# State space stage: transition powers as two 64x64 blocks, and TensorE's batches written out

## What was changed

Each 128x128 block-diagonal power is kept as two 64x64 blocks, side by side in rows 0 to 63 and 64 to 127 of a 64 column wide tile, and each product of `level`, the turning of the first power and the scan products are issued once for each block, on rows and columns 0 to 63 and 64 to 127 of TensorE. The copies of the powers are 64 instead of 128 columns wide; the scan's powers move from KM to a tile PT. The columns gathered beside the power stay as they were. TensorE's middle batches are written out, those of the other engines stay in a loop.

```diff
-GT_, OB_, PT1_ = range(3)
-KEPT = PT1_ + len(REACH)
+GT_, OB_ = range(2)
+KEPT = 2
+BLK = P // 2
+BC = BLK // N
...
-            W1 = sbuf(s0, "W1", [P, SLOT, 2 * P])
-            W2 = sbuf(s0, "W2", [P, SLOT, 2 * P])
+            W1 = sbuf(s0, "W1", [P, SLOT, P + BLK])
+            W2 = sbuf(s0, "W2", [P, SLOT, P + BLK])
...
+            blocks = [slice(BLK * y, BLK * (y + 1)) for y in range(P // BLK)]
...
-            def batches(eng, body):
+            def batches(eng, body, written_out=False):
 
                 body((0, 0), None)
-                with eng.Fori(0, (NB - 2) // 2) as i:
-                    body((2 * i + 1, 1), (2 * i, 0))
-                    body((2 * i + 2, 0), (2 * i + 1, 1))
+                if written_out:
+                    for b in range(1, NB - 1):
+                        body((b, b % 2), (b - 1, 1 - b % 2))
+                else:
+                    with eng.Fori(0, (NB - 2) // 2) as i:
+                        body((2 * i + 1, 1), (2 * i, 0))
+                        body((2 * i + 2, 0), (2 * i + 1, 1))
...
-                                nc.vector.tensor_copy(dst[:, :, P:2 * P], src[:, :, o:o + P]).then_inc(w1r[h], 1)
+                                nc.vector.tensor_copy(dst[:, :, P:P + BLK], src[:, :, o:o + BLK]).then_inc(w1r[h], 1)
...
-                                last = nc.scalar.copy(of_pair(KM[:, z], h)[:, :, PT1_ + l - LEVELS + 1], src[:, :, o:o + P])
+                                last = nc.scalar.copy(of_pair(PT[:, z], h)[:, :, l - LEVELS + 1], src[:, :, o:o + BLK])
                             if l <= LEVELS:
-                                last = nc.scalar.copy(dst[:, :, P:2 * P], src[:, :, o:o + P])
+                                last = nc.scalar.copy(dst[:, :, P:P + BLK], src[:, :, o:o + BLK])
...
-                                last = nc.tensor.matmul(scan(d)[:, j], KM[:, z, j, PT1_ + k], by_batch(hs[:, j:j + 1])[:, 0, :, 0:TPB - 1 - d],
-                                                        start=True, stop=True, skip_group_check=True)
+                                for r in blocks:
+                                    last = nc.tensor.matmul(scan(d)[r, j], PT[r, z, j, k], by_batch(hs[r, j:j + 1])[:, 0, :, 0:TPB - 1 - d],
+                                                            start=True, stop=True, skip_group_check=True)
...
                                 if l <= LEVELS:
-                                    nc.tensor.matmul(pair(0, h)[:, s % HS, 0:c + P], W2[:, s, P:2 * P], W1[:, s, P - c:2 * P], start=True, stop=True, skip_group_check=True)
-                                last = nc.tensor.matmul(pair(1, h)[:, s % HS, 0:c + P], W1[:, s, P:2 * P], W2[:, s, P - c:2 * P], start=True, stop=True, skip_group_check=True)
+                                    for r in blocks:
+                                        nc.tensor.matmul(pair(0, h)[r, s % HS, 0:c + BLK], W2[r, s, P:P + BLK], W1[r, s, P - c:P + BLK], start=True, stop=True, skip_group_check=True)
+                                for r in blocks:
+                                    last = nc.tensor.matmul(pair(1, h)[r, s % HS, 0:c + BLK], W1[r, s, P:P + BLK], W2[r, s, P - c:P + BLK], start=True, stop=True, skip_group_check=True)
...
-                                    last = nc.tensor.transpose(pair(1, h)[:, s % HS, 0:P], W1[:, s, P:2 * P], ident[:])
+                                    for r in blocks:
+                                        last = nc.tensor.matmul(pair(1, h)[r, s % HS, 0:BLK], W1[r, s, P:P + BLK], ident[r, r], start=True, stop=True, skip_group_check=True)
...
-                    batches(pe, body)
+                    batches(pe, body, written_out=True)
```

More of the change, by code:

```diff
@@ L806, in ssm @@
             KM = sbuf(s0, "KM", [P, 2, SLOT, KEPT, P])
+            PT = sbuf(s0, "PT", [P, 2, SLOT, len(REACH), BLK])
+            mask4 = sbuf(s0, "mask4", [P, BC])
             TB = sbuf(s0, "TB", [P, 2, SLOT, GC, P])
@@ L894, in _ @@
                                             pattern=[[N, GC]], channel_multiplier=-1).then_inc(mask_ready, 1)
+                    pool.wait_ge(mask_ready, 1)
+                    nc.gpsimd.tensor_tensor(mask4[:], mask[:, 0:BC], mask[:, BC:GC], op=ALU.add).then_inc(mask_ready, 1)
                     pool.wait_ge(t_steps, 1)
@@ L944, in _ @@
                     dve.wait_ge(ab_steps, 4)
-                    dve.wait_ge(mask_ready, 1)
+                    dve.wait_ge(mask_ready, 2)
                     def build(b):
@@ L953, in build @@
                         spread = mask[:].unsqueeze(1).broadcast_to([P, SLOT, GC])
-                        nc.vector.tensor_tensor(W1[:, :, P:2 * P].rearrange("p s (c n) -> p s c n", n=N),
-                                                vA[:, these, :].unsqueeze(2).broadcast_to([P, SLOT, GC, N]),
-                                                spread.unsqueeze(3).broadcast_to([P, SLOT, GC, N]), op=ALU.mult)
+                        nc.vector.tensor_tensor(W1[:, :, P:P + BLK].rearrange("p s (c n) -> p s c n", n=N),
+                                                vA[:, these, :].unsqueeze(2).broadcast_to([P, SLOT, BC, N]),
+                                                mask4[:].unsqueeze(1).unsqueeze(3).broadcast_to([P, SLOT, BC, N]), op=ALU.mult)
                         nc.vector.tensor_copy(W1[:, :, P - 1], ab[:, these])
@@ L1080, in body @@
                                 act.wait_ge(lv[h], LV * b + 1)
-                                nc.scalar.copy(of_pair(W2, h)[:, :, P:2 * P], pair(1, h)[:, :, 0:P]).then_inc(w2r[h], 1)
+                                nc.scalar.copy(of_pair(W2, h)[:, :, P:P + BLK], pair(1, h)[:, :, 0:BLK]).then_inc(w2r[h], 1)
                         for l in range(LEVELS + 2):
```

## The computation

```python
def _L1_attn_ref(x, A, Bm, Cm, Dm, ln_w, ln_b, W_out, b_out):   # A: 256 x 16 x 16
    h0 = jnp.zeros((bsz, A.shape[0], A.shape[1]), dtype=x.dtype)
    def step(h, x_t):
        h = jnp.einsum('dnm,bdm->bdn', A, h) + Bm[None] * x_t[..., None]
        y_t = jnp.einsum('dn,bdn->bd', Cm, h) + Dm * x_t
        return (h, y_t)
    _, y = jax.lax.scan(step, h0, jnp.swapaxes(x, 0, 1))
    y = jnp.swapaxes(y, 0, 1)
    y = _layernorm(y, ln_w, ln_b)
    y = jax.nn.gelu(y, approximate=False)
    return x + (y @ W_out.T + b_out)
```

## Where the time went without the edit

| | us |
|---|---|
| time, median of 3 runs | 1972.26 (1967.81 to 1976.93) |
| span of the profiled execution | 1962.7 |
| TensorE busy in it | 1658.6 (85%) |
| VectorE busy in it | 1263.2 (64%) |
| ScalarE busy in it | 985.2 (50%) |
| products of `level`, from first to last start | 1163.1 to 1421.3 |

### Profiler output for the unedited kernel

The page is one execution under the profiler, slowest core; times in us unless marked ns, Lnnn a source line. Parts: engine busy times, 40 slices in busy tenths (PEclk is TensorE's granted clock), DMA queues, the critical chain, the costliest instruction groups (busy, mean ns, idle before and its releaser), DMA issues. The chain is left out here.

```text
span 1962.7 us, 33263 instructions
## 1 busy us (share of the span) xinstructions
PE 1658.6 (85%) x10504; PEld 1111.0 (57%) x10506; DVE 1263.2 (64%) x2121; ACT 985.2 (50%) x2005; POOL 432.3 (22%) x568
## 2 busy tenths in 40 slices
PE   5949989898989898987789976999978459999990
PEld 4813333333333333323678875888976259988880
DVE  6648998898989898940568867555556752222224
ACT  3412877686868686865044422434322235555442
POOL 3026000000000000000102126212212156565550
PEclk9955999899999898988889988999988669999995
DMA  5762333333333242200000001223113912212117
GB/s 188 206 166 33 44 44 44 44 45 44 45 44 54 37 67 36 40 10 13 9 4 1 1 12 44 56 74 86 44 44 97 333 68 67 67 64 66 62 64 264
DMA packets 115337, 134.03 MB, mean 68 GB/s; under 512 B 24788, under 2 KB 89320, under 8 KB 115112
## 3 DMA queue, kind: packets, MB, share of 16 engines
q1 hardware_dynamic: 102472, 107.07, 24.6%
q0 software_dynamic: 7584, 20.72, 3.3%
q10 hardware_dynamic: 5184, 4.98, 0.7%
HBM read 88.04 MB, written 35.78 MB: 63 GB/s over the span
## 5 line engine op out<-in xcount | busy, mean ns | idle before, releaser
L1829 DVE TENSOR_REDUCE mx<-ps 128x1 f32<-128x1024 f32 x512 | 602.5, 1217 | 78.4 <-PE ps L1950 78.0
L1868 ACT ACTIVATE PR<-ps 128x512 f32<-128x512 f32 x1024 | 533.9, 603 | 233.7 <-PE ps L1989 233.6
L1950 PE MATMUL ps<-KQ 48*128 48x512 f32 x1024 | 431.5, 503 | 72.1 <-DVE mx L1829 48.7
L1989 PE MATMUL ps<-KQ 50*128 50x512 f32 x1024 | 386.9, 460 | 23.7 <-ACT PR L1868 10.1
L1989 PEld LDWEIGHTS ps<-KQ 50*128 50x128 f32 x1024 | 177.2, 192 | 342.1 <-ACT PR L1868 294.3
L1974 PE MATMUL ps<-PR,VO 128*32 128x512 f32 x2048 | 285.7, 631 | 1.9
L1950 PEld LDWEIGHTS ps<-KQ 48*128 48x128 f32 x1024 | 183.5, 203 | 124.2 <-DVE mx L1829 85.2
L1721 PEld LDWEIGHTS ps<-e_xinT,e_w 128*128 128x128 f32 x1264 | 157.8, 196 | 5.9 <-issue 1.8
L1721 PE MATMUL ps<-e_xinT,e_w 128*128 128x128 f32 x1264 | 158.5, 280 | 1.1 <-ACT e_xinT L1653 1.1
L1711 PE MATMUL ps<-eW,e_hiddenT 128*128 x632 | 154.9, 388 | 2.2 <-issue 1.1
L1888 POOL COPY VO<-V 128x512 f32<-128x512 f32 x16 | 9.8, 615 | 620.1 <-PE ps L1974 619.9
(11 more groups left out here) (274 smaller groups left out, 2241.8 us busy)
## 6 DMA issues: line engine op xcount, KB each, us to landing
KQ<-qk_parts SPq DMA_DIRECT2D x192, 128.0 KB, 5.8
qk_parts<-parts SPq DMA_DIRECT2D x8, 2048.0 KB
TB<-toeplitz_lines SPq DMA_DIRECT2D x32, 512.0 KB, 6.0
eW<-in_L_ffn_W SPq DMA_DIRECT2D x16, 512.0 KB, 7.1
eW<-in_L_ffn_W SPq DMA_DIRECT2D x8, 1024.0 KB, 12.2
e_got<-expert_outputs SPq DMA_DIRECT2D x16, 512.0 KB, 9.7
X<-in_L_attn_x SPq DMA_DIRECT2D x8, 512.0 KB, 4.7
V<-OT SPq DMA_DIRECT2D x64, 64.0 KB, 7.7
```

Source lines behind the costliest of these rows:

```text
L1829: nc.vector.tensor_reduce(mx[:, u % RING, h * QT + q:h * QT + q + 1], ps[:, b:b + 2].rearrange("p a n -> p (a n)"), AX, ALU.max, negate=Tr ...
L1868: nc.scalar.activation(PR[:, kt % 2, h], ps[:, st_bank(u, s)], ACT.Exp).then_inc(exp_done, 1)
L1950: made = nc.tensor.matmul(ps[:, max_bank(u, t) + k], kq[half(h, KROWS), 1, h % HR, q * P:(q + 1) * P], kq[half(h, KROWS), 0, h % HR, k * B ...
L1989: nc.tensor.matmul(ps[:, st_bank(u, s)], kq[half(h, AROWS), 0, h % HR, kt * P:(kt + 1) * P], kq[half(h, AROWS), 1, h % HR, qc * BANK:(qc + ...
```

## Measured

Run time went down by 2.6%.

The changed kernel takes 1919.46 us (median of 4 runs, 1916.76 to 1923.10) against 1972.58 us of the kernel before: a ratio of 0.9743, 95% interval 0.9712 to 0.9775, so 44 to 57 us less. The profiled execution has a span of 1916.2 us, 46.5 less than before.

A forecast was written before the change was run, and what follows sets the result against it. TensorE set the pace; afterwards each level would wait for drain, copy and hand-over. 35 us over seven batches, perhaps 8 for scan products and loop, 3 for the first batch: about 46 us, to 1926 us, range 1897 to 1960.

The forecast's parts named there:

- The overlap: In `level` on TensorE: two half-size blocks overlap at about 27 ns a record, a product taking 0.11 us instead of 0.22.
- The 15 us for the 68 products: TensorE's time on the 68 `level` products of a batch before the change, some 15 us, half of its work.
- The new bound: Each half's next level waits about 0.75 us for drain, copy and hand-over; a level takes 1.2 us instead of 1.8.
- the third level: In a batch's levels: VectorE's scan work already delays the third level and stays after the change; no size given.
- The loop's register work: TensorE's loop over middle batches: together with the scan's 12 products a batch, perhaps 8 us more gain.
- blocks in different rows that do not overlap: On TensorE, wide late levels cost more: about 2 us a batch lost, 1985 us; any slower outcome had 0.09.
- a clock that stays low with TensorE less busy: TensorE's clock stays at the first batch's 0.85 and returns some 15 us; milder than non-overlap, no chance of its own.

## Afterwards

### Why the prediction was right, and where its sum was off

**The main cause** of the 53 us (44 to 57 by the interval; 49.5 of it are seen in the state space stage of the two profiled executions) is that the two 64x64 blocks run at the same time on two parts of TensorE. A product of an early level went from 0.23 to 0.12 us, and a middle batch needs 21.65 us of TensorE instead of 29.52. With both products of a pair put on the same 64x64 part, with equal records, widths and copies, a product took 0.23 us again at the full clock; the kernel took 2073 us, since the clock also fell to half for 27.3 of the 44.4 us of each middle batch. With the second block left out a product still took 0.12 us.

**The overlap** was forecast from the Toeplitz products of the kernel before, which lie on four column parts of TensorE and passed at 25 ns a record: two blocks that overlap should go at about 27 ns a record, 0.11 us a product. Measured were 29 ns and 0.117 us, 0.47 us for a level of one half. That step held, although the blocks differ in rows as well as in columns. The forecast set against it 0.13 us for each of the eight records that all lie on one part. The products of the two groups in the timeline of before, beside the loads in the earlier trace rows:

```profile
1264.08 1.08 PE L1133 MATMUL ps<-TB,xs 128*32 128x128 f32 x32
...
1264.97 1.04 PE L1180 MATMUL ps<-W,Cbd 128*8 128x128 f32 x8
```

The 0.13 is the 1.04 us of the eight, in which the end of the last one is counted; their weight loads take 0.85 us together, 0.11 each, which changes nothing in the comparison: 32 records on four parts take about as long as eight on one. The counts of the forecast stand in the trace too: over eight batches the products of `level` have 1088 weight loads before (512 at L1157, 576 at L1158), which is 68 products of two records a batch, and 2176 after (1024 at L1170, 1152 at L1172), four records each. The 15 us for the 68 products is 0.22 us each; those of the late levels follow each other after up to 0.33 us (128x192).

**The new bound** is the step that was off. The forecast was that each level of a half would wait for the drain of its products, its copy and the hand-over, 1.2 us a level, which leaves 5 us a batch of gain; with 8 us in all for the scan and the loop that is some 6.1 us a batch. The gain was 6.8 us in each of six batches, 6.3 in the second and 2.4 in the first (3 forecast): 49.5 us by the trace, against 46. The trace shows what the forecast called drain, copy and hand-over at the first level, from the other half's first product to this half's next weight load: 0.83 us before (1276.24 to 1277.07) and 0.65 after (1263.70 to 1264.35), where the forecast had put 0.75. Only the first level came out as forecast: the second level's first weight load starts 1.17 us after the first level's, after 0.16 us of waiting. From the fourth level to the end of the batch TensorE was busy for all of 15.23 us, with products of the other batch between several of the levels. The stretch from the first scan product to the first Toeplitz product fell from 8.87 to 4.97 us, while the one up to the first scan product fell only from 9.47 to 8.29. So the waiting that was put at every level came at two places of a batch. That the sum lies so near is partly luck: by the forecast's own figures (68 products, 0.11 us less each) the waits took 2 us a batch of 7.5; measured, TensorE's idle time grew by 1.1 us.

**What it waits for** at these two places, the third level (1.23 us) and the first scan product (0.90 us), is VectorE, whose scan work stands between its copies, as the forecast had said of the third level. With that work over 2 of 8 channels both waits went, five of the six middle batches took 22.3 to 23.5 us instead of 24.0, and the stage was 7.6 us shorter (the kernel took 1902 us, 17 less, but more than half of these 17 lies outside the stage). The copies count for little: with 128 columns copied again a batch took 24.4 us and the kernel 1922 us. The wait for drain and copy was thus not the bound that it was made to be.

**The loop's register work** and the scan products together were forecast at 8 us. Writing out TensorE's batches alone left a middle batch at 30.8 us and the kernel at 1967 us (ratio to before 0.9984, 0.9954 to 1.0014). No gain of it is shown. The scan products alone fill that term: each of the three steps in a batch took 0.81 to 0.92 us of TensorE before and 0.43 to 0.45 after, 1.2 us a batch and some 8 us over seven, an estimate. Whether the blocks would be as fast with TensorE's loop kept was not tried.

**The ways to a slower kernel** that the forecast named were blocks in different rows that do not overlap, and a clock that stays low with TensorE less busy, for some 15 us. Neither came about in the middle batches. The blocks overlap, and the granted clock is 1.00 in the middle batches. It did fall in the first batch's stretch, from 0.85 to 0.64, and in the second batch, from 0.87 to 0.79; the first was still 2.4 us shorter, as VectorE sets its pace (busy 31.74 of 36.88 us), and the second 6.3. But the concern had more to it than the 15 us it was given. The same products in another order, all of one block and then all of the other, met half the clock inside three of six middle batches and took 1966 us, 46 more than the changed kernel; only 2.4 us of a batch, some 17 us, come from the lost overlap at the full clock.

### What to carry to other kernels

Splitting the block-diagonal product paid here because its blocks lie on different rows and columns of TensorE, where their records followed each other after 29 ns, against 59 ns on one part. For another kernel, look in its trace for records that already lie on different parts and take their spacing as the price: here 25 ns were found, 27 forecast and 29 measured. The gain was in the pairing, not in the smaller product: a half-size product that ran alone took 0.12 us, as long as two side by side. Then ask stretch by stretch whether the next engine, here VectorE with its scan work (1.23 and 0.90 us of waiting a batch), has room for the faster pace, and look at the granted clock after any change of order: here another order brought it to 0.50 inside three of six middle batches.

### What the runs showed of the hardware

The busy share of a stretch does not sort the cases in which TensorE's clock fell. In the changed kernel it was busy 21.65 of 23.97 us of a middle batch (90%), in the kernel before 29.52 of 30.74 us (96%), and the granted clock was 1.00 in both. With all level products on one 64x64 part it was busy 16.30 of 17.00 us (96%) at a granted clock of 1.00, and then the clock was 0.50 for 27.30 us; such a fall came in every middle batch. The same happened with the second block left out (11.34 of 13.70 us busy, 83%, then 17.10 us at 0.50). In these two the fall came in each middle batch 7 to 10 us after its start, when one part of TensorE had had all the products of the early levels; the clock was back at 1.00 around level 7. What the fall goes by was not measured. In both variants rows 64 to 127 of the powers are not computed, so the numbers that pass through TensorE differ too; but the kernel with all of one block first multiplies the same numbers as the changed one and met half the clock as well (0.50 from 1257.30 to 1267.60). Half the clock for part of each batch cost more than the overlap gained: 55 us with half of the level records left out.

The first output product after 64x64 records took 0.10 us longer than the one after it. Output products of the changed kernel (start us, us, operation, count), first right after 64x64 records and then once more:

```profile
1279.66 0.70 PE L1155 MATMUL ps<-hm,KM 128*128 128x256 f32 x2
1280.19 0.61 PE L1157 MATMUL ps<-ident,yl 128*128 128x128 f32 x4
1280.64 0.60 PE L1155 MATMUL ps<-hm,KM 128*128 128x256 f32 x2
1281.07 0.61 PE L1157 MATMUL ps<-ident,yl 128*128 128x128 f32 x4
```

The first takes 0.53 us to the next record, the second 0.43; in the kernel before, after 128x128 products, it was 0.43 both times (starts at 1298.57 and 1299.00, 1299.45 and 1299.88). It is so at all 14 such places of the changed kernel: 0.53 or 0.54 us right after 64x64 records, 0.43 or 0.44 for the next. What takes the 0.10 us no run separates.
